# A graph layer with a top-4 search: the first scores beside the last row's layer, the adjacency's row 1 read last

**Profiler page.** The page is one execution under the profiler, slowest core; times in us unless marked ns, Lnnn a source line. Parts: engine busy times, 40 slices in busy tenths (PEclk is TensorE's granted clock), DMA queues, the critical chain, the costliest instruction groups (busy, mean ns, idle before and its releaser), DMA issues.

```text
span 2856.4 us, 24561 instructions
## 1 busy us (share of the span) xinstructions
PE 2597.3 (91%) x9688; PEld 1611.9 (56%) x9688; DVE 2234.7 (78%) x868; ACT 1036.2 (36%) x1173; POOL 819.5 (29%) x710
## 2 busy tenths in 40 slices
PE   0579798999999996779999999999999899999998
PEld 0234344444778874556777777777777644444443
DVE  6888888887778876999999999999999912553344
ACT  0000000000656654446666666676767500000000
POOL 0000000000000000004555655565555407775500
PEclk9999999999999998999999999999999999999999
DMA  9899999997989960003343434344343489999983
GB/s 403 371 422 390 402 385 399 395 396 288 357 315 368 380 262 9 1 0 126 111 131 113 133 116 127 111 126 124 111 131 120 134 328 393 358 351 340 342 330 144
DMA packets 96498, 702.75 MB, mean 246 GB/s; under 512 B 12828, under 2 KB 26188, under 8 KB 63116
## 3 DMA queue, kind: packets, MB, share of 16 engines
q1 hardware_dynamic: 86892, 680.13, 63.1%
q0 software_dynamic: 9504, 21.22, 2.3%
HBM read 692.83 MB, written 8.47 MB: 246 GB/s over the span
## 4 chain that ended last, share of the span: by engine, by line
PE 65%; ACT 2%; DMA 1%; DVE 1%; issue 0%; SPq 0%; POOL 0%; DVEq 0%
PE score_ps L1086 27%; PE prod_ps L962 17%; PE prod_ps L1114 10%; PE prod_ps L1037 6%; PE score_ps L1079 3%; ACT scores_even L630 1%; ACT scores_odd L630 1%; DMA late_ring<-adj_tiles 1%; PE score_ps L1152 1%; PE score_ps L1143 1%; DMA y_rows<-x_y 0%; PE score_ps L1019 0%; PE score_ps L1028 0%; SPq L433 0%; DVE lower_ring L748 0%
## 5 line engine op out<-in xcount | busy, mean ns | idle before, releaser
L485 POOL TENSOR_TENSOR lower_quarters<-quarters,upper_piece 128x512 fp32r<-128x512 f32 x416 | 530.4, 1297 | 416.6 <-ACT upper_piece L604 416.6
L962 PE MATMUL prod_ps<-late_ring,y_late 128*128 128x512 f32 x1024 | 442.0, 593 | 3.1 <-DMA late_ring<-adj_tiles 3.1
L962 PE MATMUL prod_ps<-ring,y 128*128 128x512 f32 x672 | 312.8, 625 | 55.2 <-DMA ring<-adj_tiles 54.1
L1086 PE MATMUL score_ps<-z_h 128*128 128x512 f32 x1024 | 347.8, 421 | 0.0
L630 ACT COPY scores_even<-score_ps 128x1024 f32<-128x1024 f32 x256 | 259.8, 1015 | 219.9 <-PE score_ps L1086 219.9
L630 ACT COPY scores_odd<-score_ps 128x1024 f32<-128x1024 f32 x256 | 259.7, 1015 | 210.7 <-PE score_ps L1086 210.7
L671 DVE TENSOR_TENSOR half_sum<-ring 128x4096 f32<-128x4096 f32 x57 | 252.2, 4425 | 101.5 <-DMA ring<-adj_tiles 101.5
L962 PEld LDWEIGHTS prod_ps<-late_ring,y_late 128*128 128x128 f32 x1024 | 193.9, 191 | 241.1 <-issue 239.2
L1086 PE MATMUL score_ps<-z_l,z_h 128*128 128x512 f32 x1024 | 321.7, 396 | 0.0
L1086 PE MATMUL score_ps<-z_h,z_l 128*128 128x512 f32 x1024 | 316.4, 390 | 0.0
L806 DVE MAX8 top<-scores_odd 128x8 f32<-128x8192 f32 x32 | 278.2, 8695 | 29.8 <-ACT scores_odd L630 29.6
(11 more groups left out here) (113 smaller groups left out, 2867.4 us busy)
## 6 DMA issues: line engine op xcount, KB each, us to landing
ring<-adj_tiles SPq DMA_DIRECT2D x170, 2048.0 KB
late_ring<-adj_tiles SPq DMA_DIRECT2D x76, 2048.0 KB
quarters<-adj_tiles SPq DMA_DIRECT2D x208, 512.0 KB, 4.0
park<-adj_tiles SPq DMA_DIRECT2D x14, 2048.0 KB
x_y<-x_part SPq DMA_DIRECT2D x12, 512.0 KB, 4.0
y<-x_part SPq DMA_DIRECT2D x8, 512.0 KB, 10.7
work<-d_row POOLq DMA_DIRECT2D x8, 512.0 KB, 8.7
y_rows<-x_y SPq DMA_DIRECT2D x8, 512.0 KB, 5.4
```

What stands on the lines that cost most here:

```text
L485: nc.gpsimd.tensor_tensor(lower_quarters[:, b, at_c], quarters[:, b, at_c], upper_pieces[i % UP][:, :].bitcast(fp32), ALU.subtract).then_i ...
L962: last = nc.tensor.matmul(place(c * BANK), stationary(b), moving(b * SB + c * BANK), start=start and b == 0, stop=stop and b == HALF - 1)
L1086: last = nc.tensor.matmul(score_ps[:, n % 4 * BANK:(n % 4 + 1) * BANK], still[:, t * P:(t + 1) * P], moving[:, n * BANK:(n + 1) * BANK], s ...
```

**Timings so far.**

- time, median of 3 runs: 2861.67 us (2859.34 to 2866.44)
- the profiled execution's own time: 2858.2 us
- its span in the trace: 2856.4 us
- TensorE matmul busy: 2597.3 us (91%)
- VectorE busy: 2234.7 us (78%)
- ScalarE busy: 1036.2 us (36%)
- GpSimd busy: 819.5 us (29%)

**Task.**

```python
def _lap_mul(A, x):
    d = 1.0 / jnp.sqrt(jnp.sum(A, axis=-1))
    return d[:, None] * (A @ (d[:, None] * x))

def layer(x, A, W1, b1, W2, b2):
    z = leaky_relu(_lap_mul(A, x) @ W1 + b1, negative_slope=0.1)
    sq = jnp.sum(z * z, axis=-1)
    d2 = jnp.maximum(sq[:, None] + sq[None, :] - 2.0 * (z @ z.T), 0.0)
    S = jnp.exp(-jnp.sqrt(d2 + 1e-10) / 2.0)
    S = top-4 of each row of S, zero elsewhere
    return _lap_mul(S + A, x) @ W2 + b2

out = layernorm(x + layer(x, adj, W1, b1, W2, b2))
```

**Patch.**

- The rows above the diagonal are read in another order: row 1 (12 halves) comes last, and row 0 (14 halves) before it.
- In the last row the raw halves go through three of the four slots, each time the one used longest ago. The fourth slot holds the last row's own buffers (its scaled row, its squares, the rows of squares).
- Row sums of squares of the other seven rows are turned, split, stored and read back while the last row is still being multiplied (at its eighth half); those of the last row follow by a smaller store and two smaller loads.
- ScalarE makes the upper parts of rows 0 and 2 of z in the last row's reading. The other parts are made in the order in which the first block's pairs of chunks need them; the last row's come last.
- The first block of scores has its own order: chunks 4 and 5, then the last row's squares and the turn of their sums, then chunks 2 and 3, 6 and 7, 0 and 1 (chunk 1 is that of the last row). Each pair waits for its own parts of z only, and all but the last pair for the early column terms only. The last row's W1 product and sums go to the other accumulator (prod_ps), so that they can stand beside scores.
- In blocks 1 to 11 the column terms and scores go chunk by chunk, each waiting for its own half of the accumulator, instead of pair by pair.
- sq is set to zero at the start, since it is turned once while the last row's part is not there.

```diff
+    Z_ROWS = [SUPERS - 1, SUPERS - 3, SUPERS - 2, *range(SUPERS - 4, 1, -1), 0, 1]
+
     def down(k):
-        return k and SUPERS - 1 - k if k > 2 else (SUPERS - 1, SUPERS - 3, SUPERS - 2)[k]
+        return Z_ROWS[k]
...
+    LOWER_AT = {5: row_start(3), 4: row_start(4), 3: row_start(5), 2: row_start(5) + 4, 1: row_start(6)}
+    LAST = SUPERS - 1
+    LAST_Z = down(LAST)
+    UPPER_Z = [0, 2, 4, 5, 6, 3, 7, 1]
+    LOWER_Z = [0, 4, 5, 2, 3, 6, 7, 1]
+    FIRST_PAIRS = [2, 1, 3, 0]
...
+        lap_last = at("lap_last", E + (HCOLS + SB) * WORD, [P, SB])
+        z_sq_last = at("z_sq_last", E + (HCOLS + 3 * SB) * WORD, [P, SB])
...
+        raw_slots, raw_before = [], []
+        for v in range(row_start(SUPERS)):
+            slot = (2 * len(ring_tiles) - 4 + v) % SLOTS
+            if v >= row_start(LAST):
+                slot = min(range(SLOTS - 1), key=lambda i: max(u for u in range(v) if raw_slots[u] == i))
+            raw_before.append(max((u for u in range(v) if raw_slots[u] == slot), default=None))
+            raw_slots.append(slot)
+
         def raw_at(v):
-            return (2 * len(ring_tiles) - 4 + v) % SLOTS * HCOLS
+            return raw_slots[v] * HCOLS
...
+        sums_last = prod_ps[:, 0:PER]
+        z_last = prod_ps[:, SB:2 * SB]
+        rows_last = prod_ps[0:BLOCKS, BANK:BANK + P]
...
             sp.wait_ge(s_split, 5)
-            sp.dma_start(sq_rows.rearrange("r b p -> b r p"), rows_bf[:, :, :]).then_inc(s_sqst, 16)
-            sp.wait_ge(s_sqst, 16)
-            sp.wait_ge(s_prod_half, 2 * PROD2)
-            sq_flat = sq_rows.rearrange("r (q g b) p -> g r q (b p)", g=4, b=BANK // P)
+            store_sq(0, LAST_Z)
+            store_sq(LAST_Z + 1, SUPERS)
+            sp.wait_ge(s_sqst, 32)
             for g in range(4):
-                sp.dma_start(neg_half_sq[32 * g:32 * g + 3, :].rearrange("r (q c) -> r q c", c=BANK),
-                             sq_flat[g]).then_inc(s_sqld, 16)
+                load_sq(g, g // 2, SUPERS // 2)
+            sp.wait_ge(s_split, 10)
+            store_sq(LAST_Z, LAST_Z + 1)
+            sp.wait_ge(s_sqst, 48)
+            for g in (2, 3):
+                load_sq(g, 0, 1)
...
+            def upper_z(c):
+                nc.scalar.copy(z_h[:, c * SB:(c + 1) * SB], conv1_t[:, c * SB:(c + 1) * SB]).then_inc(s_zh, 1)
+
             for v in range(2, row_start(SUPERS)):
                 upper_half(v)
+                if v == LAYER_AT[LAST - 1] + 6:
+                    act.wait_ge(s_sqps, LAST)
+                    upper_z(0)
+                    upper_z(2)
                 for k in range(SUPERS - 1):
                     if v == LAYER_AT[k] + 2:
                         pre_activation(k)
                     if v == LAYER_AT[k] + 3:
                         square(k)
-            last = SUPERS - 1
-
-            def upper_z(c):
-                nc.scalar.copy(z_h[:, c * SB:(c + 1) * SB], conv1_t[:, c * SB:(c + 1) * SB]).then_inc(s_zh, 1)
-
             act.wait_ge(s_prod_half, 2 * PROD2)
-            for c in range(SPLIT_FIRST, SUPERS):
+            for c in (4, 5, 6):
                 upper_z(c)
-            pre_activation(last)
-            square(last)
-            act.wait_ge(s_sqps, SUPERS)
-            for c in range(SPLIT_FIRST):
-                upper_z(c)
+            act.wait_ge(s_lap, SUPERS)
+            upper_z(3)
+            pre_activation(LAST)
+            upper_z(7)
+            square(LAST)
+            upper_z(1)
...
+            def split_sq(n, rows):
+                dve.wait_ge(s_sqt, n + 1)
+                if n > 0:
+                    dve.wait_ge(s_sqst, 32)
+                elif n == 0:
+                    dve.wait_ge(s_prod_half, high_done(max(u for u in range(row_start(LAST)) if raw_slots[u] == SLOTS - 1)))
+                nc.vector.tensor_scalar(rows_t[:, 1, :], rows, -0.5, None, ALU.mult).then_inc(s_split, 1)
+                dve.wait_ge(s_split, n * 5 + 1)
...
+                if v == LAYER_AT[LAST - 1] + 6:
+                    split_sq(0, rows_ps)
+            add_row(LAST)
+            lap(LAST)
+            dve.wait_ge(s_prod_half, 2 * PROD2)
...
+            for count in range(3):
+                lower_z(count)
+            leaky(LAST)
+            for count in range(3, 5):
+                lower_z(count)
+            copy_sq(LAST)
+            split_sq(1, rows_last)
+            for count in range(5, SUPERS):
+                lower_z(count)
...
+            def transpose_sq(rows_done, rows):
+                pe.wait_ge(s_sq, rows_done)
+                nc.tensor.matmul(rows, sq[:, :], ident[:, :], start=True, stop=True).then_inc(s_sqt, 1)
...
+                    if v == LAYER_AT[LAST - 1] + 5:
+                        transpose_sq(LAST, rows_ps)
+            first_layer(LAST)
...
+            def first_search():
+                for pos, q in enumerate(FIRST_PAIRS):
+                    pe.wait_ge(s_zl, max(LOWER_Z.index(c) for c in (0, 2 * q, 2 * q + 1)) + 1)
+                    pe.wait_ge(s_sqld, 64 if q > 0 else 96)
+                    if pos > 0:
+                        pe.wait_ge(s_evac, 2 * pos)
+                    else:
+                        pe.wait_ge(s_split, 5)
                     column_terms((2 * q, 2 * q + 1))
                     for c in (2 * q, 2 * q + 1):
-                        inner_products(t, c)
-                    if t >= LAG:
-                        for i in range(q * PB, q * PB + PB):
+                        inner_products(0, c)
+                    if pos == 0:
+                        squares(LAST)
+                        transpose_sq(SUPERS, rows_last)
+
+            def search(t):
+                for c in range(PER):
+                    if t < LAG:
+                        pe.wait_ge(s_evac, t * PER + c - 1)
+                        column_terms((c,))
+                    elif c % 2 == 0:
+                        pe.wait_ge(s_evac, t * PER + c)
+                        column_terms((c, c + 1))
+                    inner_products(t, c)
+                    if t >= LAG and c % 2 == 1:
+                        for i in range(c // 2 * PB, c // 2 * PB + PB):
                             piece(t - LAG, i)
...
+            first_search()
+            for t in range(1, BLOCKS):
```

More of the change, by code:

```diff
@@ L27, in resnorm_graph_kernel @@
     F = P
-    SPLIT_FIRST = SUPERS // 2
     LAG = PER + 4
@@ L188, in resnorm_graph_kernel @@
         x_res = [y_stage[:, :, :].rearrange("p h n -> p (h n)"), x_y2[:, :]]
-        rows_t = at("rows_t", 6 * ROWS, [BLOCKS, 3, P])
-        rows_bf = at("rows_bf", 6 * ROWS + 3 * P * WORD, [BLOCKS, 3, P], bf16)
+        rows_t = at("rows_t", E + HCOLS * WORD, [BLOCKS, 3, P])
+        rows_bf = at("rows_bf", E + HCOLS * WORD + 3 * P * WORD, [BLOCKS, 3, P], bf16)
         ident = sb("ident", [P, P])
@@ L333, in _, with store_sq, load_sq @@
                     v = row_start(k) + j * 2 + h
-                    free = [(s_prod_half, high_done(v - SLOTS))] if v >= SLOTS else tile_used(ring_tiles[v // 2 - 2], h)
+                    free = tile_used(ring_tiles[v // 2 - 2], h) if v < SLOTS else [(s_prod_half, high_done(raw_before[v]))]
                     load_half(TILES1 + v // 2, down(k), down(k) + 1 + j, h, whole_slot(v), free)
+            sq_flat = sq_rows.rearrange("r (q g b) p -> g r q (b p)", g=4, b=BANK // P)
+            def store_sq(first, last):
+                sp.dma_start(sq_rows[:, first * PER:last * PER, :].rearrange("r b p -> b r p"),
+                             rows_bf[first * PER:last * PER, :, :]).then_inc(s_sqst, 16)
+            def load_sq(g, first, last):
+                sp.dma_start(neg_half_sq[32 * g:32 * g + 3, first * BANK:last * BANK].rearrange("r (q c) -> r q c", c=BANK),
+                             sq_flat[g][:, first:last, :]).then_inc(s_sqld, 16)
             sp.wait_ge(s_split, 5)
-            sp.dma_start(sq_rows.rearrange("r b p -> b r p"), rows_bf[:, :, :]).then_inc(s_sqst, 16)
-            sp.wait_ge(s_sqst, 16)
-            sp.wait_ge(s_prod_half, 2 * PROD2)
-            sq_flat = sq_rows.rearrange("r (q g b) p -> g r q (b p)", g=4, b=BANK // P)
+            store_sq(0, LAST_Z)
+            store_sq(LAST_Z + 1, SUPERS)
+            sp.wait_ge(s_sqst, 32)
             for g in range(4):
-                sp.dma_start(neg_half_sq[32 * g:32 * g + 3, :].rearrange("r (q c) -> r q c", c=BANK),
-                             sq_flat[g]).then_inc(s_sqld, 16)
+                load_sq(g, g // 2, SUPERS // 2)
[4 more added lines that the diff above has]
+                load_sq(g, 0, 1)
             def load_group(g):
@@ L466, in _ @@
             nc.gpsimd.memset(ones_bf[:, :], 1.0).then_inc(s_memset, 1)
+            nc.gpsimd.memset(sq[:, :], 0.0).then_inc(s_memset, 1)
             pool.wait_ge(s_drows, 1)
@@ L543, in pre_activation @@
                     act.wait_ge(s_z, k)
-                nc.scalar.activation(pre_z[:, :], z_ps, ACT.Identity, bias=b1[:, 0:1]).then_inc(s_prez, 1)
```

(52 more changed lines are left out.)

**Outcome.** Faster: a run takes 0.74% less time than it did.

The changed kernel took 2839.5 us (median of 6 runs, 2834.55 to 2845.51) beside 2858.95 us for the kernel before in the same runs (2854.79 to 2866.44). The ratio is 0.9926, 95% interval 0.9913 to 0.9938: faster by 0.74%, or 21.2 us (17.7 to 24.9). Differences like this one are the ratio applied to the time before; the two medians as they stand differ by 19.5 us. The forecast was 14.7 us (0.51%), so the direction held and the size was too small. The profiled execution took 2838.22 us with a span of 2836.4 us, 20.0 us under the span before.

What follows compares the result with a forecast made beforehand. Where the change acts, dependent work was taken to bound the kernel, from the last matrix product to VectorE's first block. Sum: 2861.7 less 13, less 3, plus 1.5 is about 2847 us, range 2839 to 2857.

Steps and rivals of the forecast that it cites:

- The first block: Search start: VectorE gets its first finished block of scores at about 1095 instead of 1108.36, a gain of 13 us.
- five VectorE operations: Before the first scores: last row's sum, scaling and three lower parts, about 1.2 us each, first pair at 1072.5 us.
- four pairs: First block of scores: its four pairs of chunks take 19.4 us, as in the kernel before.
- squares and turn: First block: the last row's squares and turn stand between the pairs of chunks, an estimated 3 us.
- The other chain: Last row's column terms: ready at about 1090; one pair of 4.5 us behind it also ends at 1095.
- single-chunk passes: Search, 1108.36 to 1300: they let VectorE, busy 188.64 of 191.64 us, run unbroken, gaining up to 3 us.
- The slots: Last row's reading: three raw slots make nearly every load leave one half-tile, 5.4 us, later; expected loss 1 to 2 us.
- The fear that each of the twelve halves loses 2 us: Last row: late loads make each half 2 us longer, 24 us against 16, giving 2870 us; chance of slower 0.05.
- The lead carried on: After the early search: TensorE is busy without a break, so the lead is carried on, not lost; no size given.

**Why the prediction was right in direction and too small.**

**The main cause.** The change won 21.2 us (0.74%) for two reasons that add up. The search's first block starts on scores that do not need the last row's column terms: VectorE got its first finished block 28.8 us after the last row was complete and not 42.0. Of these 13.3 us, 8.6 hang on not waiting for the last row's terms, and most of the rest on the smaller store and loads that are left for them. And in the passes of blocks 1 to 11 TensorE goes chunk by chunk and not pair by pair, which took another 6.3 us off the way to block 12, from where TensorE is busy almost without a break and hands the lead on to the end. With the pairs put back alone the kernel took 2847.55 us and lost 9.2 of the 21.2 us; with the first block made to wait for all column terms it took 2848.93 us and lost 9.5. The passes alone, in the kernel before, won 5.1 us (2.0 to 8.3).

The spans of the two profiled executions differ by 20.0 us, made up so: the last row +1.8, the first block -13.3, from the first block to block 12 -6.3, from there to the first load behind the search -0.5, the tail from that load to the end -1.9, and +0.2 ahead of the last row. The tail looks like chance and not like the change: it took 580.4 us before and 578.5 in the changed kernel, but 581.3 with the pairs put back and 581.0 with the first block made to wait, where its code is that of the changed kernel. So some 18 us of the 20.0 are the change's. Of the 5 us between the forecast and the 20.0, 3.3 are the passes, and most of the rest is the tail.

**The first block: right, to the microsecond by luck.** The forecast said that five VectorE operations, four pairs, and about 3 us of squares and turn set the first block, at 1095 and not 1108.36, a gain of 13. Measured from the last row's end the gain is 13.3, and the first scores stood behind three lower parts as forecast. The other chain, the last row's column terms, was forecast to end at the same time; it did not show: the last pair was released by ScalarE's copy of the pair ahead of it. The fit is closer than the sum deserved. The first scores came 6.0 us after the last row's sum, as forecast; squares and turn took 2.5 us and not 3; and the first pair took 5.2 us because TensorE ran it at a granted clock of 0.57. With the pairs put back alone the same first pair ran at 1.00 and took 3.2 us, and the first block came 26.7 us after the sum: the clock moves this place by 2 us between executions.

**The passes: the term that was mis-sized.** The forecast allowed single-chunk passes up to 3 us, taken as VectorE's idle time between its first block and 1300 us (188.64 busy of 191.64). The distance from first block to block 12 shrank by 6.3 us in the changed kernel, and by the same 6.3 in the kernel before with the passes changed alone, which took 0.9982 of its time (0.9971 to 0.9993). Two things were left out. VectorE gained 4.1 us to block 11, because without a wait each MAX8 also starts 0.09 us before FIND_INDEX8 ends: its block went from 17.8 to 17.4 us. And VectorE is not the engine that bounds what follows: from block 12 on it is TensorE, and TensorE came to block 12 another 2.2 us ahead, 1286.53 against VectorE's block 11 at 1288.68, where before both stood at 1304.2. The forecast had only asked how much more VectorE could work, and put TensorE's own way to block 12 at nothing. That way can be followed in the traces: TensorE reached block 12 17.84 us after VectorE began block 10 (1286.34 to 1304.18) in the kernel before, and 15.20 us after it (1271.33 to 1286.53) in the changed one, while VectorE needs 17.4 us for that block.

**The slots: the sum right, its cause only in part.** The forecast was a loss of 1 to 2 us from later loads in the last row; the row lost 1.8 us in the profiled execution, and 1.3 and 1.2 in two other executions of the same row. But TensorE's wait for a late load was only 0.8 us of the 1.8; most of the rest is that TensorE was busy 0.9 us longer, 0.43 of it with the turn of the other rows' sums, which the forecast left out. The fear that each of the twelve halves loses 2 us did not come true: with three slots alone, in the kernel before, the last row took 83.4 and not 80.1 us in one execution.

**The lead carried on: right.** TensorE was busy 830 of 830 us from 1420 on. Block 12 came 17.65 us earlier and the first load behind the search 18.1.

**What stays open.** The timed 21.2 us carry some 3.6 us either way, and the losses of 9.2 and 9.5, each the difference of two such numbers, some 5; that is wider than what the traces differ by, so the split between the terms rests on the traces, one execution each. The 0.5 us between block 12 and the first load behind the search were not taken apart.

**What to carry to other kernels.**

When a serial stretch stands between two stages, look for the part of the next stage that needs only what is ready, and put the late piece last: here one pair of four needed the last row, and its chain of squares, store and load vanished behind the other three. When two engines run close to the same pace, size a change by when the engine that bounds the stage behind arrives there, and not by the idle time of the one that sets the pace meanwhile. And if an accumulator has two halves, wait for each half by itself: waiting for both made a pair of chunks take 4.46 us where two single chunks took 3.80, and so made the faster engine the slower one.

**What the runs showed of the hardware.**

The end of the second reading moved by 8.5 us between executions in which the code ahead of it is the same (last row's sum at 1066.35 and 1074.82): single absolute places of a trace do not compare across executions of this kernel, distances do.

With chunks, TensorE waits for VectorE once a block, and its clock can fall behind that wait. In the changed kernel (PE timeline) it waited 2.25 us and then worked without a break. Its granted clock was still 1.00 up to 1273.3, then 0.54 from 1273.3 to 1277, and 1.00 again from there to 1280: it fell to the lower of its two levels (1.2 GHz) and came back to the higher one (2.4 GHz). Two chunks took 2.67 and 2.65 us instead of 1.90:

```profile
1269.54 0.62 PE L1138 MATMUL score_ps<-z_h,z_l 128*128 128x512 f32 x2
1272.41 0.39 PE L1131 MATMUL score_ps<-neg_half_sq,ones_bf 3*128 3x512 bf16 x2 [2.25 <-ACT scores_odd L669]
1272.73 0.72 PE L1138 MATMUL score_ps<-z_h 128*128 128x512 f32 x2
1273.30 1.00 PE L1138 MATMUL score_ps<-z_l,z_h 128*128 128x512 f32 x2
1274.09 1.06 PE L1138 MATMUL score_ps<-z_h,z_l 128*128 128x512 f32 x2
...
1277.17 0.63 PE L1138 MATMUL score_ps<-z_h,z_l 128*128 128x512 f32 x2
```

The granted clock from 1100 to 1280 was 0.98. VectorE lost nothing by this, since its block 11 started without a wait. But the slow chunks lie right ahead of block 12, where TensorE's arrival counts; whether their 1.5 us reached the end, no run shows. The Trainium skill (TensorE: Matmul & The Clock Gate, section "HAM oscillation — how this bites in real kernels") says of a matmul loop that waited for its loads that each next pass started at the lower of the engine's two clocks, 1.2 instead of 2.4 GHz. The trace agrees that the clock fell behind a wait (1.00 to 0.54), with the difference that the slow spell began behind the first matmuls after the wait and not with them.
